# First attention of a two-attention kernel: GpSimd multiplies the numerators by the inverses and adds the field's part

## The chip, the cores and the metric

The kernel runs on 1 core of one Trainium2 chip. The metric is the device time of one execution in microseconds (us), the median of several runs. Five engines work side by side, each in its own program order: TensorE (PE, with its weight loads as PEld), VectorE (DVE), ScalarE (ACT), GpSimd (POOL) and SyncE (SP, which only issues DMAs here). They wait for each other on semaphores.

## What is computed

Per batch (8 batches of 256 positions and 256 features, 16 heads of 16):

```
# first attention ("A"), L0_cond
attn = softmax(q k^T / sqrt(HD))
mod  = attn * coh[..., None]                      # coh: a sigmoid gate per head and query
mod  = mod / (mod.sum(-1, keepdims=True) + 1e-08)
fa   = softmax(fp @ pe^T)                         # the field: one weight per position and batch
mod  = (1 - 0.21) * mod + 0.21 * fa[:, None, :, None]
out  = (mod @ v) @ Wout.T + bout
# second attention ("B"), L0_attn: causal, on out
scores = where(mask, -inf, q k^T * d**-0.5);  ctx = softmax(scores) @ v
x = x + ctx @ out_proj_w.T + out_proj_b
# then a spectral map of x, folded into one matrix
x = x + ffn(cond2(x))
```

In the field's term fa depends on the query only, so fa times the sum of v over all keys is one product per feature and query.

## The kernel before

The program is one software pipeline, written out by hand. A step s (STEPS, from -1 to 10) has a first half with 16 slots (SCORE_A) and a second half with 12 (SCORE_B). Every engine's block runs through the same steps and slots in its own code, and the order there is the order in which the engine executes; nothing is reordered. In step s the kernel works on four batches at once:

- first half: attention A of batch s (transposed scores scoreT_a, exponentials on ScalarE, weighing of the values, weigh("A")), the scores for the maxima of A of batch s + 1, the projections of A of batch s + 2, and the end of B of batch s - 3 (its output product, leave_out).
- second half: attention B of batch s - 2 (scoreT_b, exponentials, weigh("B")), the scores for the maxima of B of batch s - 1, and between them the normalisation of A of batch s with the projection of B that reads it, project_b(s).

Weighing goes by units of a 128-feature tile and a block of 128 keys; units 0 and 1 of B are the two key blocks of tile 0. The causal mask of B is laid on the exponentials by GpSimd: hide_later_keys (L315) makes 12 masks per batch, number k waits for exponential k and counts seen up by one. weigh("B", b, unit) on TensorE (L1065) waits for seen to reach 4, 6, 10 or 12 of its batch (units 0 to 3). In the second half unit 0 stands in slot 5, unit 1 in slot 7, unit 2 in slot 11.

Normalisation of A on VectorE, normalise_a, comes in pieces, one per slot from slot 2 of the second half on, each behind a maximum (maxima, L679): piece 1 and 2 collect numerators (A["num"]) and sums (A["sums"]); piece 3 multiplies the sums by the gate (L740) and takes reciprocals of one half (A["inv"], L724); piece 4 takes the other half and unpacks the inverses, one per head, to A["den"], one per feature, with a shuffle for each of two tiles (L729); pieces 5 and 6 multiply num by den (L750) and add the field's part, FA times vsum, into A["o"] (L754), tile by tile. The semaphore norm["A"] counts all of these, 14 per batch: at + 10 after the two unpackings, at + 12 when the first tile of A["o"] is written, at + 14 when the second is (O_READY).

project_b (L868) multiplies A["o"] by the folded weights w2qk: slot 7 and 8 for one output and its two tiles, slot 9 and 10 for the other. Within a slot of the second half TensorE's order is: transposed scores (L1045), scores with their mask product (L1010, L1013), then hidden and values_a (slots 2 to 5, L857), weigh("B"), project_b. project_b in slot 9 also waits for store_v_a (L664), by which VectorE frees the bank side[1].

GpSimd's order in a step: remainders, lows and stack_low (L324, L333, L341 and two DMA issues, the split of Q and K into bfloat16 parts), residual (L352), the store of a result and the load of the next residual, then the 12 masks. In steps 0 and 1 there are no masks, because B starts two steps later; in step 7 the work on later batches of A has run out.

Of the kernel before, what the change touches and what calls it, by code (L numbers as in the profile page):

```python
# [13 lines left out]
P = 128  # L14
# [3 lines left out]
KT = E // P  # L18
# [54 lines left out]
def there(batch):  # L73

    return 0 <= batch < NB
# [7 lines left out]
def program(nc, d, out):  # L83
    with ExitStack() as ctx:
# [89 lines left out]
        ecoh = sb("ecoh", [H, S])  # L174
        Gh = sb("Gh", [H, S])
        G = sb("G", [P, S])
        tick = sb("tick", [1, 1])
        xsum = sb("xsum", [P, NB, KT])
        vsum = sb("vsum", [P, KT, NB])
# [39 lines left out]
        hid_mm, hid_sb = sem("hid_mm"), sem("hid_sb")  # L219
        z_mm, z_exp, g_sb = sem("z_mm"), sem("z_exp"), sem("g_sb")  # L220
        g_in = sem("g_in")
        x_sum = sem("x_sum")
        vs_mm, vs_sb = sem("vs_mm"), sem("vs_sb")
        out_mm, res_sb, out_sb = sem("out_mm"), sem("res_sb"), sem("out_sb")
# [67 lines left out]
        @block.gpsimd  # L292
        def _(pool):
            for b in range(2):
                pool.dma_start(x[:, b], d["xT"][b]).then_inc(x_in[b], 16)
            pool.memset(half[:], -0.5).then_inc(consts, 1)
            pool.memset(ones[:], 1.0).then_inc(consts, 1)

            def causal_masks():
                pool.memset(mask[:], 0.0).then_inc(consts, 1)  # L300
                pool.wait_ge(consts, 3)

                pool.affine_select(out=mask[:], in_=mask[:], compare_op=ALU.is_ge, fill=MASKED, base=0,
                                   pattern=[[0, 4], [-1, P]], channel_multiplier=1).then_inc(consts, 1)


            def hide_later_keys(b, k):

                pool.wait_ge(t_exp["B"], SCORE_B * b + k + 1)
                tile, i = k // 6, k % 6  # L310
                if i < 4:
                    block = prob[0][:, i * 2 * S:(i + 1) * 2 * S].rearrange("p (h s) -> p h s", s=S)[:, :, 0:P]
                else:
                    block = prob[1][:, (i - 4) * 4 * P:(i - 3) * 4 * P].rearrange("p (h s) -> p h s", s=P)
                pool.affine_select(out=block, in_=block, compare_op=ALU.is_ge, fill=0.0, base=0,  # L315
                                   pattern=[[0, 2 if i < 4 else 4], [1, P]], channel_multiplier=-1).then_inc(seen, 1)

            def remainders(n, b):

                att = ATT[n]  # L320
                part = att["part"][b % len(att["part"])]
                for c, i in enumerate((1, 0)):
                    pool.wait_ge(high[n], 2 * b + c + 1)
                    pool.tensor_tensor(att["r"][:, i, :], att["f"][:, i, :], part[:, i, 0, :],  # L324
                                       ALU.subtract).then_inc(rest[n], 1)

            def lows(n, b):

                att = ATT[n]
                part = att["part"][b % len(att["part"])]  # L330
                for c, i in enumerate((1, 0)):
                    pool.wait_ge(mid[n], 2 * b + c + 1)
                    pool.tensor_tensor(part[:, i, 2, :], att["r"][:, i, :], part[:, i, 1, :],  # L333
                                       ALU.subtract).then_inc(low[n], 1)

            def stack_low(n, b):

                att = ATT[n]
                pool.wait_ge(low[n], 2 * (b + 1))
                at_least(pool, t_mm[n], SCORES[n] * (b - 1))  # L340
                pool.tensor_tensor(tick[:], half[0:1, :], half[0:1, :], ALU.add)  # L341
                for part, slot, name in STACK:
                    if part == 2:
                        pool.dma_start(att[name][b % 2][slot * HD:(slot + 1) * HD, :, :],
                                       att["part"][b % len(att["part"])][:, "QK".index(name), part, :]
                                       ).then_inc(low_in[n][b % 2], 16)

            def residual(b):

                pool.wait_ge(xo_in, 16 * (b + 1))  # L350
                for k in range(KT):
                    last_add = pool.tensor_tensor(xres[:, k, :], xres[:, k, :], bias_bc[:], ALU.add)  # L352
                last_add.then_inc(res_sb, 1)

            def store(b):

                pool.wait_ge(out_sb, b + 1)
                pool.dma_start(out[b], ybuf[:]).then_inc(y_out, 16)

            pool.wait_ge(consts, 2)  # L360
            remainders("A", 0)
            lows("A", 0)
            stack_low("A", 0)
            for b in range(2, NB):
                pool.dma_start(x[:, b], d["xT"][b]).then_inc(x_in[b], 16)
            causal_masks()
            pool.wait_ge(dve_set, 5)
            pool.tensor_tensor(fst[:, 4:5], fst[:, 3:4], half[0:NB, :], ALU.pow).then_inc(pool_set, 1)
            remainders("A", 1)
            lows("A", 1)  # L370
            for s in STEPS:
                if there(s - 1):
                    remainders("B", s - 1)
                if there(s - 3):
                    if s == 3:
                        pool.wait_ge(cp_set, 20)
                    residual(s - 3)
                if there(s - 1):
                    lows("B", s - 1)
                    stack_low("B", s - 1)  # L380
                if s >= 0 and there(s + 2):
                    remainders("A", s + 2)
                    lows("A", s + 2)
                if there(s + 2):
                    stack_low("A", s + 2)
                if there(s - 3):
                    store(s - 3)
                if there(s - 2):
                    pool.dma_start(xres[:], d["xo"][s - 2]).then_inc(xo_in, 16)
                if there(s - 2):  # L390
                    for k in range(SCORE_B):
                        hide_later_keys(s - 2, k)
                if s == -1:
                    pool.wait_ge(dve_set, 13)
                    pool.tensor_tensor(qn[:, 2:3], qn[:, 0:1], half[:], ALU.pow).then_inc(pool_set, 1)
                    pool.tensor_tensor(qn[:, 3:4], qn[:, 1:2], half[:], ALU.pow).then_inc(pool_set, 1)
            pool.wait_ge(y_out, 16 * NB)
# [151 lines left out]
        def _(dve):  # L549
# [182 lines left out]
            def normalise_a(b, piece):  # L732

                at = NORM["A"] * b
                if piece < 3:
                    read_weighed("A", b, piece)
                if piece == 3:
                    dve.wait_ge(norm["A"], at + 5)
                    dve.wait_ge(g_in, 16 * (b + 1))
                    dve.tensor_tensor(A["sums"][:], G[:], A["sums"][:], ALU.mult).then_inc(norm["A"], 1)  # L740
                    invert("A", b, 0, at + 6)
                if piece == 4:
                    invert("A", b, 1, at + 6)
                    unpack("A", 0, at + 8)
                    unpack("A", 1, at + 8)
                if piece > 4:
                    k = piece - 5
                    cols = slice(k * S, (k + 1) * S)
                    dve.wait_ge(norm["A"], at + 9 + k)
                    dve.tensor_tensor(A["num"][:, cols], A["num"][:, cols], A["den"][:, cols], ALU.mult).then_inc(norm["A"], 1)  # L750
                    dve.wait_ge(norm["A"], at + 11 + 2 * k)
                    dve.wait_ge(vs_sb, 1)
                    at_least(dve, v_mm["B"], b)
                    dve.scalar_tensor_tensor(A["o"][:, k, :], FA[:, b, :], vsum[:, k, b:b + 1],  # L754
                                             A["num"][:, cols], ALU.mult, ALU.add).then_inc(norm["A"], 1)


            def normalise_b(b, piece):
# [27 lines left out]
            for s in STEPS:  # L786
# [33 lines left out]
                for k in range(SCORE_B):  # L820
                    if there(s - 1):
                        if k < 4:
                            maxima("B", s - 1, k, slice(4 * k, 4 * k + 4), P, 0)
                        else:
                            maxima("B", s - 1, k, slice(2 * k - 8, 2 * k - 6), S, 1)
                    if k == 2 and there(s + 1):
                        store_max("A", s + 1)
                    if there(s) and 1 < k < 8:
                        normalise_a(s, k - 1)
                    if k == 8 and there(s + 1):  # L830
                        store_v_a(s + 1)
                    if there(s - 2):
                        if k == 10:
                            normalise_b(s - 2, 0)
# [516 lines left out]
```

## Time and profile before

| What | Value |
| --- | --- |
| Time, median of 3 runs (lowest to highest) | 455.98 us (455.18 to 457.17) |
| Time of the profiled execution, and its span | 456.31 us, 454.6 us |
| Mean granted TensorE clock over the span | 0.926 of full speed |
| Instructions counted by the profile | 7781 |
| Length of a steady step | 40.84 us |

The time of an execution is a little more than its span, which goes from the first instruction to the last. A profile of an engine's busy share says how much of the span its instructions filled; matmuls are pipelined, so a busy TensorE is not one at its peak. The granted clock is what a throttle let through, as a share of 2.4 GHz. L12 is line 12 of the kernel before.

### The profile page before, as it was taken

Reading aid. Unit: us, or ns where it says so; the run is one execution under the profiler, and the core shown is the slowest. Engines: PE = TensorE matmul, PEld = TensorE weight load, DVE = VectorE, ACT = ScalarE, POOL = GpSimd, SP = SyncE. Lnnn points to the kernel's source line nnn. Section 1 sums busy time; section 2 is a strip of 40 time slices with the busy share of each in tenths; the row PEclk is TensorE's granted clock in tenths of the full one; section 3 lists DMA queues with packets and bytes.
Section 4 is the critical chain, followed back from the end, with each engine's and each line's share of the span. In section 5 each row is a group of like instructions: output and inputs, shape, how many; then the busy total and the mean of one; then the engine's idle time right before and its main releaser. Section 6 shows DMA issues by size and latency. Waiting matters only on the chain.

```text
span 454.6 us, 7781 instructions
## 1 busy us (share of the span) xinstructions
PE 382.3 (84%) x2930; PEld 261.6 (58%) x2930; DVE 290.3 (64%) x593; ACT 220.4 (48%) x446; POOL 168.4 (37%) x259
## 2 busy tenths in 40 slices
PE   3893989898997998999899899989898988567762
PEld 3661457585664656677666667765565545344441
DVE  2046578663587569688877968787796466537140
ACT  1610004722842774875577477658456754234330
POOL 1742000511431452736264454527044342614330
PEclk9995559999998999999999999999999998959786
DMA  7998022190985969486594949467510910940100
GB/s 217 294 215 130 9 40 21 29 112 3 136 104 56 115 81 121 63 92 110 78 112 53 161 54 115 74 118 88 65 50 22 130 50 1 115 71 3 48 0 23
DMA packets 33788, 38.39 MB, mean 84 GB/s; under 512 B 7240, under 2 KB 29256, under 8 KB 33752
## 3 DMA queue, kind: packets, MB, share of 16 engines
q1 hardware_dynamic: 30296, 27.42, 43.6%
q0 software_dynamic: 3456, 10.49, 12.2%
q8 instruction: 23, 0.38, 0.4%
q14 instruction: 13, 0.11, 0.1%
HBM read 9.25 MB, written 2.10 MB: 25 GB/s over the span
## 4 chain that ended last, share of the span: by engine, by line
PE 55%; DVE 17%; SPq 8%; DMA 7%; issue 5%; ACT 5%; POOL 1%; ACTq 0%; DVEq 0%
PE side L868 12%; PE weighed L1065 8%; PE score L997 5%; PE scoreT L1027 5%; PE side L979 5%; PE side L857 4%; DVE nmaxB L679 4%; SPq L247 4%; DMA QA<-partA 4%; DMA QB<-partB 3%; SPq L237 3%; PE scoreT L1045 3%; PE score L857 3%; PE score L1013 3%; DVE invA L724 3%
## 5 line engine op out<-in xcount | busy, mean ns | idle before, releaser
L437 ACT ACTIVATE prob<-scoreT 128x512 f32<-128x512 f32 x224 | 131.0, 600 | 151.1 <-PE scoreT L1045 81.6
L679 DVE TENSOR_REDUCE nmaxA<-score 128x2 f32<-128x512 f32 x128 | 85.5, 684 | 48.8 <-PE score L997 47.8
L679 DVE TENSOR_REDUCE nmaxB<-score 128x2 f32<-128x512 f32 (+1 forms) x96 | 65.2, 683 | 33.2 <-PE score L1013 32.3
L315 POOL TENSOR_SCALAR_AFFINE_SELECT prob<-prob 128x256 f32<-128x256 f32 (+1 forms) x96 | 45.7, 485 | 83.3 <-ACT prob L437 81.9
L997 PE MATMUL score<-KA,QA 96*128 96x256 bf16 x256 | 52.0, 289 | 10.4 <-DMA QA<-partA 6.6
L1027 PE MATMUL scoreT<-QA,KA 98*128 98x256 bf16 x256 | 48.9, 274 | 4.3 <-ACT prob L437 3.6
L1045 PE MATMUL scoreT<-QB,KB 98*128 98x256 bf16 (+1 forms) x256 | 38.8, 257 | 11.3 <-DMA QB<-partB 8.8
L868 PE MATMUL side<-oA,w2qk 128*128 128x256 f32 x128 | 36.3, 411 | 10.7 <-DVE oA L754 10.5
L324 POOL TENSOR_TENSOR rA<-fA,partA 128x512 f32<-128x512 f32 x16 | 18.5, 1156 | 57.6 <-ACT partA L423 57.6
L1013 PE MATMUL score<-KB,QB 96*128 96x128 bf16 (+1 forms) x256 | 38.4, 253 | 0.0
L1027 PEld LDWEIGHTS scoreT<-QA,KA 98*128 98x128 bf16 x256 | 21.7, 98 | 29.0 <-issue 10.5
L1045 PEld LDWEIGHTS scoreT<-QB,KB 98*128 98x128 bf16 x256 | 20.9, 101 | 27.6 <-DMA QB<-partB 9.4
L997 PEld LDWEIGHTS score<-KA,QA 96*128 96x128 bf16 x256 | 23.9, 100 | 21.2 <-DVE nmaxA L679 7.8
L1065 PE MATMUL weighed<-prob,VA 128*32 128x256 f32 x512 | 34.3, 385 | 1.1 <-ACT prob L437 1.0
L868 PE MATMUL side<-x,w_wqk 128*128 128x256 f32 x128 | 33.6, 396 | 1.0 <-DMA w_wqk<-wqk_in 1.0
L868 PEld LDWEIGHTS side<-oA,w2qk 128*128 128x128 f32 x128 | 23.7, 204 | 16.6 <-issue 12.2
L1010 PE MATMUL score<-mask,identb 128*128 128x256 bf16 (+1 forms) x96 | 31.2, 325 | 2.1 <-DVE nmaxB L679 1.7
L1065 PE MATMUL weighed<-prob,VB 128*32 128x128 f32 (+1 forms) x512 | 29.3, 351 | 1.0 <-POOL prob L315 0.8
L324 POOL TENSOR_TENSOR rB<-fB,partB 128x512 f32<-128x512 f32 x16 | 18.3, 1157 | 27.8 <-ACT partB L423 27.8
L1013 PEld LDWEIGHTS score<-KB,QB 96*128 96x128 bf16 x256 | 23.6, 102 | 7.5 <-issue 1.4
L868 PEld LDWEIGHTS side<-x,w_wqk 128*128 128x128 f32 x128 | 23.5, 200 | 4.1 <-DMA w_wqk<-wqk_in 1.1
L333 POOL TENSOR_TENSOR partA<-rA,partA 128x512 bf16<-128x512 f32 x16 | 18.4, 1157 | 19.1 <-ACT partA L432 19.1
(174 smaller groups left out, 609.9 us busy)
## 6 DMA issues: line engine op xcount, KB each, us to landing
KA<-partA SPq DMA_DIRECT2D x40, 128.0 KB, 6.8
QA<-partA SPq DMA_DIRECT2D x40, 128.0 KB, 7.0
KB<-partB SPq DMA_DIRECT2D x40, 128.0 KB, 5.3
QB<-partB SPq DMA_DIRECT2D x40, 128.0 KB, 5.6
x<-xT_in POOLq DMA_DIRECT2D x8, 256.0 KB, 11.2
xres<-xo_in POOLq DMA_DIRECT2D x8, 256.0 KB, 7.2
y_out_dram<-ybuf POOLq DMA_DIRECT2D x8, 256.0 KB, 5.1
QA<-partA POOLq DMA_DIRECT2D x8, 128.0 KB, 4.8
```

The lines of the kernel that those rows point to most:

```text
L315: pool.affine_select(out=block, in_=block, compare_op=ALU.is_ge, fill=0.0, base=0, pattern=[[0, 2 if i < 4 else 4], [1, P]], channel_multi ...
L324: pool.tensor_tensor(att["r"][:, i, :], att["f"][:, i, :], part[:, i, 0, :], ALU.subtract).then_inc(rest[n], 1)
L437: act.activation(prob[unit % 2][:, at:at + 2 * S], scoreT[k % 2][:], ACT.Exp, scale=SCALE).then_inc(t_exp[n], 1)
L679: dve.tensor_reduce(to, score[k % 2][:].rearrange("p (h s) -> p h s", s=cols), AX.X, ALU.max, negate=True).then_inc(s_max[n], 1)
L857: m = pe.matmul(ps, lhsT, rhs, start=i == 0, stop=i == len(terms) - 1)
L868: mm = pe.matmul(ps[:, m * S:(m + 1) * S], weights[:, k, i * E + m * P:i * E + (m + 1) * P], src[:, k, :], start=k == 0 and m == 0, stop=k ...
L997: mm = pe.matmul(score[k % 2][:, i * S:(i + 1) * S], A["Q"][b % 2][0:SHIFT, h, cut(tile)], A["K"][b % 2][0:SHIFT, h, :], start=True, stop= ...
L1010: pe.matmul(ps[:].rearrange("p (h s) -> p h s", h=n)[:, :, cols - P:cols], identb[:], mask[:, 0:n, :], start=True, stop=False, skip_group_ ...
L1013: mm = pe.matmul(ps[:, i * cols:(i + 1) * cols], B["Q"][b % 2][0:SHIFT, h, cut(tile)], B["K"][b % 2][0:SHIFT, h, 0:cols], start=False, sto ...
L1027: mm = pe.matmul(scoreT[k % 2][:, i * S:(i + 1) * S], A["K"][b % 2][0:KDIM, h, cut(unit % KT)], A["Q"][b % 2][0:KDIM, h, :], start=True, s ...
L1045: mm = pe.matmul(ps[:, i * cols:(i + 1) * cols], B["K"][b % 2][0:KDIM, h, cut(keys)], B["Q"][b % 2][0:KDIM, h, S - cols:S], start=True, st ...
L1065: mm = pe.matmul(weighed[tile][32 * g:32 * g + 32, (i + 1) * S - cols:(i + 1) * S], v[b % len(v)][:, keys, tile * PAIRS + g, HD * i:HD * i ...
```

## The change

VectorE's pieces 5 and 6 go: normalise_a ends with the unpacking of the inverses. GpSimd gets two functions. field_part(b) makes FA times vsum for both tiles into a new buffer field and counts a new semaphore fields; it waits for the field and the sums of v, both made once at the start, and for the previous batch's 14 counts of norm["A"]. attended(b, k) waits for both unpackings, multiplies num by den, and adds field into A["o"] for tile k, with the same counts of norm["A"] as before. In GpSimd's loop over the masks field_part stands after mask 1, attended for tile 0 after mask 3 and for tile 1 after mask 4. TensorE's, ScalarE's and SyncE's code is unchanged.

```diff
@@ program @@
+        field = sb("field", [P, KT * S])
+        fields = sem("fields")
@@ gpsimd @@
+            def attended(b, k):
+
+                cols, at = slice(k * S, (k + 1) * S), NORM["A"] * b
+                pool.wait_ge(norm["A"], at + 10)
+                pool.tensor_tensor(A["num"][:, cols], A["num"][:, cols], A["den"][:, cols], ALU.mult).then_inc(norm["A"], 1)
+                at_least(pool, v_mm["B"], b)
+                pool.wait_ge(fields, b + 1)
+                pool.wait_ge(norm["A"], at + 11 + 2 * k)
+                pool.tensor_tensor(A["o"][:, k, :], field[:, cols], A["num"][:, cols], ALU.add).then_inc(norm["A"], 1)
+
+            def field_part(b):
+
+                pool.wait_ge(vs_sb, 1)
+                pool.wait_ge(cp_set, 11)
+                at_least(pool, norm["A"], NORM["A"] * b)
+                for k in range(KT):
+                    c = pool.tensor_scalar(field[:, k * S:(k + 1) * S], FA[:, b, :], vsum[:, k, b:b + 1], None, ALU.mult)
+                c.then_inc(fields, 1)
...
-                if there(s - 2):
-                    for k in range(SCORE_B):
+                for k in range(SCORE_B):
+                    if there(s - 2):
                         hide_later_keys(s - 2, k)
+                    if there(s) and k == 1:
+                        field_part(s)
+                    if there(s) and k in (3, 4):
+                        attended(s, k - 3)
@@ vector, normalise_a @@
-                if piece > 4:
-                    k = piece - 5
-                    cols = slice(k * S, (k + 1) * S)
-                    dve.wait_ge(norm["A"], at + 9 + k)
-                    dve.tensor_tensor(A["num"][:, cols], A["num"][:, cols], A["den"][:, cols], ALU.mult).then_inc(norm["A"], 1)
-                    dve.wait_ge(norm["A"], at + 11 + 2 * k)
-                    dve.wait_ge(vs_sb, 1)
-                    at_least(dve, v_mm["B"], b)
-                    dve.scalar_tensor_tensor(A["o"][:, k, :], FA[:, b, :], vsum[:, k, b:b + 1],
-                                             A["num"][:, cols], ALU.mult, ALU.add).then_inc(norm["A"], 1)
@@ vector, second half @@
-                    if there(s) and 1 < k < 8:
+                    if there(s) and 1 < k < 6:
                         normalise_a(s, k - 1)
```

GpSimd in the second half of step 2, before: the load of the residual, twelve masks in a row, then the next step's first remainder.

```order
L389 DMA xres<-xo_in 128x512
L315 AFFINE_SELECT prob0<-prob0 128x2x128 [waits t_expB] x4
L315 AFFINE_SELECT prob1<-prob1 128x512 [waits t_expB] x2
L315 AFFINE_SELECT prob0<-prob0 128x2x128 [waits t_expB] x4
L315 AFFINE_SELECT prob1<-prob1 128x512 [waits t_expB] x2
L324 TENSOR_TENSOR rB<-fB,partB0 128x512 [waits highB] x2
```

The masks stand without anything between them. GpSimd at the same place after the change (masks are L317 there):

```order
L410 DMA xres<-xo_in 128x512
L317 AFFINE_SELECT prob0<-prob0 128x2x128 [waits t_expB] x2
L366 TENSOR_SCALAR field<-FA,vsum 128x256 [waits normA,cp_set,vs_sb]
L366 TENSOR_SCALAR field<-FA,vsum 128x256
L317 AFFINE_SELECT prob0<-prob0 128x2x128 [waits t_expB] x2
L354 TENSOR_TENSOR numA<-numA,denA 128x256 [waits normA]
L358 TENSOR_TENSOR oA<-field,numA 128x256 [waits normA,fields,v_mmB]
L317 AFFINE_SELECT prob1<-prob1 128x512 [waits t_expB]
L354 TENSOR_TENSOR numA<-numA,denA 128x256 [waits normA]
L358 TENSOR_TENSOR oA<-field,numA 128x256 [waits normA,fields,v_mmB]
L317 AFFINE_SELECT prob1<-prob1 128x512 [waits t_expB]
L317 AFFINE_SELECT prob0<-prob0 128x2x128 [waits t_expB] x4
```

Six operations of normalisation now stand among the first six masks, and masks 4 and 5 (the two on prob1) have come behind operations that wait for norm["A"].

VectorE in the second half of step 3, before, from the second reciprocal on:

```order
L724 RECIPROCAL invA<-sumsA 128x128 [waits normA]
L729 STREAM_SHUFFLE denA<-invA 128x256 [waits normA] x2
L679 TENSOR_REDUCE nmaxB<-score0 128x2 [waits s_mmB]
L750 TENSOR_TENSOR numA<-numA,denA 128x256 [waits normA]
L754 SCALAR_TENSOR_TENSOR oA<-FA,vsum,numA 128x256 [waits v_mmB,vs_sb,normA]
L679 TENSOR_REDUCE nmaxB<-score1 128x2 [waits s_mmB]
L750 TENSOR_TENSOR numA<-numA,denA 128x256 [waits normA]
L754 SCALAR_TENSOR_TENSOR oA<-FA,vsum,numA 128x256 [waits v_mmB,vs_sb,normA]
L679 TENSOR_REDUCE nmaxB<-score0 128x2 [waits s_mmB]
```

Each maximum is followed by one pair for a tile of A["o"]. VectorE at the same place after the change:

```order
L749 RECIPROCAL invA<-sumsA 128x128 [waits normA]
L754 STREAM_SHUFFLE denA<-invA 128x256 [waits normA] x2
L704 TENSOR_REDUCE nmaxB<-score0 128x2 [waits s_mmB]
L704 TENSOR_REDUCE nmaxB<-score1 128x2 [waits s_mmB]
L704 TENSOR_REDUCE nmaxB<-score0 128x2 [waits s_mmB]
```

The two pairs between the maxima have left; what stood behind them has moved up.

TensorE, whose order the change leaves as it was, in slot 7 of the second half of step 2 (lines of the kernel after; weighed0<-prob1 is unit 1 of B):

```order
L1060 MATMUL scoreT1<-QB0,KB0 128x256 [waits t_expB]
L1060 MATMUL scoreT1<-QB0,KB0 128x256
L1025 MATMUL score1<-mask,identb 128x2x128 [waits s_maxB]
L1028 MATMUL score1<-KB1,QB1 128x256 x2
L1080 MATMUL weighed0<-prob1,VB0 32x128 [waits seen]
L1080 MATMUL weighed0<-prob1,VB0 32x128 x7
L883 MATMUL side0<-oA,w2qk 128x256 [waits normA,hid_sb]
```

Nothing moved here: unit 1 of B, which waits for the masks, stands ahead of the product that reads A["o"].

## Rows read from the trace of the kernel before

**Rows 1.** The page, busy us, share of the span and instructions of each engine.

```profile
PE 382.3 (84%) x2930; PEld 261.6 (58%) x2930; DVE 290.3 (64%) x593; ACT 220.4 (48%) x446; POOL 168.4 (37%) x259
```

**Rows 2.** One step: stretch, length, TensorE busy (instructions), granted clock, DMA share, GB/s.

```profile
207.40:248.24 40.84, 39.34 (x348) 1.00 0.71 95
```

**Rows 3.** TensorE's waits: line, waited for, us in total, times, longest.

```profile
PE side L868 <- DVE oA L754: 10.5, 7, 2.7
```

**Rows 4.** Chain of waits in step 4: start us, us, what.

```profile
216.56 0.86 DVE invA L724
...
219.97 1.10 PE side L868 x4
```

**Rows 5.** VectorE's timeline, step 4: start us, us, engine, line, operation [idle before].

```profile
214.39 0.64 DVE L740 TENSOR_TENSOR sumsA<-G,sumsA 128x256 f32<-128x256 f32 x1
...
217.80 0.44 DVE L729 STREAM_SHUFFLE denA<-invA 128x256 f32<-128x256 f32 x1
...
219.34 0.48 DVE L754 SCALAR_TENSOR_TENSOR oA<-FA,vsum,numA 128x256 f32<-128x256 f32 x1
...
220.34 0.41 DVE L750 TENSOR_TENSOR numA<-numA,denA 128x256 f32<-128x256 f32 x1
```

**Rows 6.** TensorE's timeline, step 4; the last row is of its weight loads.

```profile
215.97 1.07 PE L1065 MATMUL weighed<-prob,VB 128*32 128x256 f32 x16
...
218.18 0.65 PE L1065 MATMUL weighed<-prob,VB 128*32 128x128 f32 x16
219.97 1.10 PE L868 MATMUL side<-oA,w2qk 128*128 128x256 f32 x4 [1.14 <-DVE oA L754]
...
223.06 0.51 PEld L868 LDWEIGHTS side<-oA,w2qk 128*128 128x128 f32 x3 [0.31 <-DVE VA L664]
```

**Rows 7.** Timelines of GpSimd (masks 3, 4, 5) and ScalarE (exponential 5), step 4.

```profile
212.53 0.41 POOL L315 TENSOR_SCALAR_AFFINE_SELECT prob<-prob 128x256 f32<-128x256 f32 x1 [0.44 <-ACT prob L437]
214.12 0.64 POOL L315 TENSOR_SCALAR_AFFINE_SELECT prob<-prob 128x512 f32<-128x512 f32 x1 [1.18 <-ACT prob L437]
215.54 0.64 POOL L315 TENSOR_SCALAR_AFFINE_SELECT prob<-prob 128x512 f32<-128x512 f32 x1 [0.79 <-ACT prob L437]
...
214.88 0.60 ACT L437 ACTIVATE prob<-scoreT 128x512 f32<-128x512 f32 x1
```

**Rows 8.** GpSimd: L352 by group (busy us, mean ns), then two rows of its timeline.

```profile
L352 POOL TENSOR_TENSOR xres<-xres,bias_bc 128x256 f32<-128x256 f32 x16 | 11.9, 762 | 0.0
...
207.19 1.16 POOL L333 TENSOR_TENSOR partA<-rA,partA 128x512 bf16<-128x512 f32 x1 [1.64 <-ACT partA L432]
208.42 0.19 POOL L341 TENSOR_TENSOR tick<-half 1x1 f32<-1x1 f32 x1
```

**Rows 9.** Stretches of steps 1 and 7, columns as in rows 2.

```profile
141.00:146.00 5.00, 5.00 (x20) 0.66 0.15 14
376.00:382.00 6.00, 4.76 (x19) 0.72 0.00 0
```

**Rows 10.** Timelines of VectorE and TensorE, step 1.

```profile
135.12 0.40 DVE L740 TENSOR_TENSOR sumsA<-G,sumsA 128x256 f32<-128x256 f32 x1
...
138.29 0.43 DVE L729 STREAM_SHUFFLE denA<-invA 128x256 f32<-128x256 f32 x1
...
140.30 1.10 PE L868 MATMUL side<-oA,w2qk 128*128 128x256 f32 x4 [2.68 <-DVE oA L754]
...
141.66 2.03 PE L868 MATMUL side<-oA,w2qk 128*128 128x256 f32 x4
```

**Rows 11.** Timelines of VectorE and TensorE, step 7.

```profile
375.23 0.43 DVE L729 STREAM_SHUFFLE denA<-invA 128x256 f32<-128x256 f32 x1
...
377.24 2.03 PE L868 MATMUL side<-oA,w2qk 128*128 128x256 f32 x4 [2.11 <-DVE oA L754]
```

**Rows 12.** Timelines of VectorE and TensorE, step 0.

```profile
94.66 0.44 DVE L729 STREAM_SHUFFLE denA<-invA 128x256 f32<-128x256 f32 x1
...
96.96 2.75 PE L868 MATMUL side<-oA,w2qk 128*128 128x256 f32 x12
```

## The prediction

> **What bounds the kernel now.** I read the page's busy shares first [rows 1]: TensorE is busy 84% of the span, VectorE 64%, GpSimd 37%. A share is a mean over stages, so the next view is the busy time of one steady step [rows 2]: of 40.84 us TensorE works 39.34, so only 1.5 us of a step are free on it, and no more than that can be given back when it is made to wait longer. The list of waits says where most of the 1.5 us goes [rows 3]: 10.5 us in 7 waits of L868 (project_b) for VectorE's L754, the instruction that writes A["o"]. The chain of waits agrees [rows 4]: in this step it runs on VectorE through the second invA at 216.56 and enters TensorE at 219.97 with L868. So the kernel is TensorE in its fixed order, plus one place per step, slots 7 to 9 of the second half, where TensorE waits for what normalise_a makes. The change rewrites exactly that place.
>
> The timelines of that place in step 4: VectorE ends its second unpacking at 217.80 + 0.44 = 218.24, runs a maximum, then L750 and L754; oA's first tile is there at 219.34 + 0.48 = 219.82 [rows 5]. TensorE begins the weighing of unit 1 (L1065) at 218.18 and L868 at 219.97, 0.15 after the tile [rows 6]. GpSimd masks probabilities as the exponentials come; the last two masks that unit 1 needs, masks 4 and 5, start at 214.12 and 215.54 [rows 7].
>
> **The change part by part.**
> Removed from VectorE: 16 multiplications of 0.41 us and 16 L754 of 0.48, 14.2 us [rows 5]. In a steady step they stand behind the unpacking, with one maximum ahead of each pair, and VectorE's next work after them is a maximum of scores that TensorE writes only behind its own wait. I count the relief itself at nothing: TensorE's order hides it.
>
> Added to GpSimd: two field products, two multiplications and two additions per batch. The trace has no GpSimd multiplication, but L352 is an operation of the same engine, shape and type with two inputs: 0.76 us [rows 8]. I take 0.76 for each moved operation, its nearest row. The bounds are 0.58 (half of L333's 1.16 for twice the elements) and 0.89 (twice the mean of VectorE's 0.41 and 0.48). The Trainium skill (GPSIMD Engine Reference, section 3.1 Elementwise — side-by-side cycle accounting) speaks against the move: it states that a two-input addition of 2048 elements takes GpSimd 1.96 times as long as VectorE. The rows here give 1.6 to 1.9 times; by the page's factor each would be an estimated 0.87 us and the sum some 2.6 us higher.
>
> The field products have one tensor input: between 0.41 (a mask of that size, [rows 7]) and 0.76 us each, so 0.8 to 1.5 us between masks 1 and 2. Their cover: mask 3 ends at 212.53 + 0.41 = 212.94, and TensorE takes unit 0, which needs it, at 215.97, 3 us later [rows 6, 7]. Cost zero; uncovered they would cost up to 1.5 us a step, 9 in all. Their waits (cp_set, vs_sb, the previous batch's count in norm) are met long before.
>
> The new wait is the point. attended(s, 0) stands after mask 3 and attended(s, 1) after mask 4, in one in-order queue, and each waits for the unpacked inverses (norm at + 10). Masks 4 and 5 are queued behind it. TensorE's unit 1 needs six masks (seen at 12 b + 6), and in TensorE's order unit 1 stands ahead of L868. Before, mask 5 had ended at 215.54 + 0.64 = 216.18, 2 us ahead of its use. Now, in step 4:
> The unpacking ends at 218.24. L740 took 0.64 there, beside mask 4, and 0.40 in step 1, where no mask runs [rows 5, 10]; with mask 4 held back I take 0.24 off: 218.00. The Trainium skill (SBUF — State Buffer, Who interferes with whom) names a lock: a VectorE instruction with two SBUF inputs and a GpSimd instruction that reads SBUF shut each other out. The two rows agree with it; by a trace in which the 0.24 stayed, the sum would be 1.2 us higher.
> A signal to GpSimd costs 0.06 (exponential done at 214.88 + 0.60, mask at 215.54), a wait on its own last result 0.07 (L333 done at 208.35, L341 at 208.42) [rows 7, 8]. Then multiply 0.76, own signal 0.07, add 0.76, mask 0.64, multiply 0.76, 0.07, add 0.76, mask 0.64: 4.46 us. With a signal of 0.06 at either end TensorE sees mask 5 at 218.00 + 0.06 + 4.46 + 0.06 = 222.58. Unit 1 takes 0.65 [rows 6], so L868 starts at 223.23 and not at 219.97: 3.26 us later. oA is long there by then: the old wait is gone, and a longer one stands ahead of it.
> Steps 2 to 6 are alike: 5 x 3.26 = 16.3 us. Step 7 by its own rows [rows 11]: 375.23 + 0.43, then 0.06 + 4.46 + 0.06 + 0.65 gives 380.89 against 377.24: 3.65 us.
>
> Steps 0 and 1 have no masks. Step 1 [rows 10]: the unpacking ends at 138.29 + 0.43 = 138.72, oA's first tile at 138.72 + 0.06 + 1.59 = 140.37 and L868 at 140.52 against 140.30; the second tile 1.59 later at 141.96, with the signal 142.11 against L868's 141.66: 0.45 us in all. Step 0 [rows 12]: the first tile lands at 94.66 + 0.44 + 0.06 + 1.59 = 96.75, in time for 96.96; the second at 98.34, with the signal 98.49, where TensorE wants it about 97.88 (a third of 2.75 behind 96.96): 0.61 us.
>
> **The clock.** In step 1 TensorE stood still before L868 at 140.30 for 2.68 us, by that row. From 141 to 146 its mean granted clock was 0.66: 3.4 of the 5 us at 0.50, that is 1.2 instead of 2.4 GHz, so 1.7 us of work lost. Step 7 waits 2.11 us and has 0.72 over 6 us, again 3.4 us slow; L868's four matmuls took 2.03 there against 1.10 in step 4 [rows 6, 9, 10, 11]. The steady step, whose wait is some 1.1, shows 1.00 throughout [rows 2]. In the new order TensorE stands still in steps 2 to 6 from about 218.2 to 222.58, 4.4 us, longer than either. I take one slow stretch of 1.7 us per step, less the 0.31 for which its weight load waits at 223.06 for VectorE's VA [rows 6], which a slower TensorE would not: 1.4 x 5 = 7.0 us. Bounds: 0 (the slow time falls wholly into the wait) and 3.4 a step (twice as long). Steps 1 and 7 have paid already.
>
> **The sum.** 16.3 + 3.65 + 0.45 + 0.61 + 7.0 = 28.0 us. The profiled execution took 456.31 us (span 454.6), within 0.1% of the median 455.98; I add to its own time: 484.3 us, 6.1% more.
>
> **The rivals.**
> No clock loss: the slow stretch falls into the wait; 456.3 + 21.0 = 477.3. For it: 4.4 us leave room, if the clock falls early in them. Against: in steps 1 and 7 the slow time came behind the wait.
> Slow stretch twice as long: 1.7 x 5 = 8.5 more, 492.8. For it: the standstill is longer than in step 1. The field products uncovered would give about as much (9).
> Absorbed: TensorE waits for mask 5, but the step gives it back. It can give back 1.5 us at most [rows 2]. For no change mask 5 would have to be there by 219.3 (219.97 less unit 1's 0.65), 1.3 us behind the inverses, in which not two of the six operations fit.
> Faster: VectorE's queue is the true limit, and the 14.2 us taken from it come off the end: 442. For it: VectorE is 64% busy, and TensorE's largest wait names it. It decides only if unit 1 goes at 218.18 as before, that is if masks 4 and 5 aren't held behind attended; and even then oA's first tile lands at 218.00 + 0.06 + 1.59 = 219.65, 0.17 us ahead of now. Both queues run in order, so I hold it very unlikely.
>
> **How the numbers follow.** Forecast (wait and one slow stretch) 0.70; no clock loss, 477.3, 0.12; longer stretch or uncovered fields, 493, 0.08; a smaller loss through shorter GpSimd operations or give-back, about 468, 0.04; no change 0.02; faster, 442, 0.04. Operations of 0.58 take 4 x 0.18 x 6 = 4.3 us off, of 0.89 add 3.1. The range that should hold 8 in 10 runs from 474 (no clock loss and somewhat shorter operations) to 492 (most of a second slow stretch). About 0.5% is what a measurement of this kernel can tell from no change: faster by more than that 0.04, within it 0.02, slower 0.94.
>
> **What would show it.** Right: in steps 2 to 7 the weighing of unit 1 waits some 4 us for GpSimd's mask 5, the waits of L868 for oA are gone there, GpSimd's multiplications and additions take about 0.76, masks 4 and 5 stand behind them, a step lasts about 40.84 + 3.26 + 1.4 = 45.5 us, and the granted clock is 0.50 for some 3 us of each. Wrong: unit 1 still starts right behind the scores ahead of it, or the step stays near 41 us with TensorE's idle time moved elsewhere, or the clock stays at 1.00 (then 477).

## The result and the profile after

The kernel after takes 487.61 us (median of 4 runs, 486.7 to 491.72) against 455.58 before (4 runs, 454.43 to 457.17): a ratio of 1.074, 95% interval 1.070 to 1.078. The forecast was 484.3 us, 474 to 492. The profiled execution has a span of 484.9 us, 30.3 more than before.

One label first: the stretch from 207 to 248 us, which the text ahead and the prediction call step 4, is step 3 by the loop's count (the first step with a store). The numbers and the count of steady steps (2 to 6) aren't touched by that. Below it is step 3.

The page's busy shares after, to be read against [rows 1]:

```profile
PE 395.6 (82%) x2922; PEld 269.5 (56%) x2930; DVE 275.7 (57%) x561; ACT 220.3 (45%) x446; POOL 204.6 (42%) x307
```

VectorE has 14.6 us less to do and GpSimd 36.2 more. TensorE is busy 13.3 us longer with the same matmuls, which is the first sign of a slower clock. TensorE's waits (line, waited for, us in total, times, longest), against [rows 3]:

```profile
PE weighed L1080 <- POOL prob L317: 28.3, 9, 5.6
...
PE side L883 <- POOL oA L358: 3.3, 2, 3.0
```

The 10.5 us of waiting for A["o"] are down to 3.3, in steps 0 and 1 only. In their place stands a wait of L1080 for GpSimd's masks, 28.3 us. Of these, 27.0 are unit 1 of B in steps 2 to 7: 4.27 to 4.29 us each in steps 2 to 6, and the longest, 5.6, in step 7. The timeline of TensorE in step 3 shows where, against [rows 6]:

```profile
222.92 0.27 PE L1025 MATMUL score<-mask,identb 128*128 128x256 bf16 x1
223.03 0.38 PE L1028 MATMUL score<-KB,QB 96*128 96x256 bf16 x2
227.69 0.65 PE L1080 MATMUL weighed<-prob,VB 128*32 128x128 f32 x16 [4.27 <-POOL prob L317]
228.26 2.07 PE L883 MATMUL side<-oA,w2qk 128*128 128x256 f32 x4
230.13 0.63 PE L1060 MATMUL scoreT<-QB,KB 98*128 98x256 bf16 x2
```

Unit 1 starts after 4.27 us of standstill behind its scores, and the L883 that follows it runs at half speed (2.07). GpSimd in the same stretch, against [rows 7]:

```profile
216.89 1.83 POOL L366 TENSOR_SCALAR field<-FA,vsum 128x256 f32<-128x256 f32 x2
218.68 0.76 POOL L317 TENSOR_SCALAR_AFFINE_SELECT prob<-prob 128x256 f32<-128x256 f32 x2
223.27 0.72 POOL L354 TENSOR_TENSOR numA<-numA,denA 128x256 f32<-128x256 f32 x1 [3.83 <-DVE denA L754]
224.16 0.72 POOL L358 TENSOR_TENSOR oA<-field,numA 128x256 f32<-128x256 f32 x1 [0.17 <-POOL numA L354]
224.83 0.63 POOL L317 TENSOR_SCALAR_AFFINE_SELECT prob<-prob 128x512 f32<-128x512 f32 x1
225.44 0.72 POOL L354 TENSOR_TENSOR numA<-numA,denA 128x256 f32<-128x256 f32 x1
226.33 0.72 POOL L358 TENSOR_TENSOR oA<-field,numA 128x256 f32<-128x256 f32 x1 [0.17 <-POOL numA L354]
227.00 1.35 POOL L317 TENSOR_SCALAR_AFFINE_SELECT prob<-prob 128x512 f32<-128x512 f32 x3
```

GpSimd has masks 0 to 3 done at 219.44, 1.7 us ahead of unit 0, and then idles 3.83 us in front of the first multiplication, with mask 4 behind it, whose exponential was long there. Mask 5 is the first of the three at 227.00; TensorE goes on at 227.69. VectorE's gate product took 0.41 and not 0.64, as [rows 5] against [rows 10] had suggested:

```profile
219.56 0.41 DVE L765 TENSOR_TENSOR sumsA<-G,sumsA 128x256 f32<-128x256 f32 x1
```

The granted clock (fifth column) around the standstill of steps 2 to 7, in stretches of 8 us; the columns are those of [rows 2], which had 1.00:

```profile
179.00:187.00 8.00, 6.02 (x31) 0.59 0.10 9
226.00:234.00 8.00, 6.31 (x42) 0.79 0.17 16
272.00:280.00 8.00, 6.84 (x36) 0.57 0.07 7
318.00:326.00 8.00, 6.14 (x39) 0.79 0.11 11
365.00:373.00 8.00, 6.63 (x37) 0.59 0.00 0
406.00:414.00 8.00, 6.87 (x38) 0.59 0.01 2
```

A mean of 0.79 over 8 us is 3.4 us at 0.50, one of 0.57 to 0.59 is 6.6 to 6.9: the standstill is followed by one slow stretch in steps 3 and 5 and by twice as much in steps 2, 4, 6 and 7. Its length doesn't tell them apart: steps 2 to 6 stand still alike, to 0.02 us.

### The profile page after: what moved, and what is told of

It reads as the page before. It is cut to its first block, busy times and chain, and to the rows that moved or that the text cites. A ratio compares the mean times of both kernels' runs of the same rounds, so it can differ in the third digit from the quotient of the medians.

```text
span 484.9 us, 7797 instructions
## 1 busy us (share of the span) xinstructions
PE 395.6 (82%) x2922; PEld 269.5 (56%) x2930; DVE 275.7 (57%) x561; ACT 220.3 (45%) x446; POOL 204.6 (42%) x307
## 3 DMA queue, kind: packets, MB, share of 16 engines
q0 software_dynamic: 3456, 10.49, 11.5%
## 4 chain that ended last, share of the span: by engine, by line
PE 51%; DVE 17%; SPq 7%; POOL 7%; DMA 6%; issue 6%; ACT 5%; POOLq 0%; ACTq 0%; DVEq 0%
PE side L883 12%; PE weighed L1080 8%; PE score L1012 5%; PE scoreT L1042 5%; PE side L994 4%; SPq L249 4%; PE scoreT L1060 3%; PE side L872 3%; PE score L1028 3%; DMA QA<-partA 3%; DVE nmaxB L704 3%; SPq L239 3%; DMA QB<-partB 3%; DVE invA L749 3%; POOL prob L317 2%
## 5 line engine op out<-in xcount | busy, mean ns | idle before, releaser
L704 DVE TENSOR_REDUCE nmaxA<-score 128x2 f32<-128x512 f32 x128 | 85.6, 685 | 46.6 <-PE score L1012 45.6
L704 DVE TENSOR_REDUCE nmaxB<-score 128x2 f32<-128x512 f32 (+1 forms) x96 | 64.7, 684 | 77.8 <-PE score L1028 77.3
L317 POOL TENSOR_SCALAR_AFFINE_SELECT prob<-prob 128x256 f32<-128x256 f32 (+1 forms) x96 | 44.9, 482 | 61.3 <-ACT prob L462 60.9
L1080 PE MATMUL weighed<-prob,VB 128*32 128x128 f32 (+1 forms) x512 | 30.2, 359 | 28.5 <-POOL prob L317 28.3
L1060 PE MATMUL scoreT<-QB,KB 98*128 98x256 bf16 (+1 forms) x256 | 41.0, 268 | 10.7 <-DMA QB<-partB 8.4
L883 PE MATMUL side<-oA,w2qk 128*128 128x256 f32 x128 | 44.5, 482 | 3.3 <-POOL oA L358 3.3
L1028 PE MATMUL score<-KB,QB 96*128 96x128 bf16 (+1 forms) x256 | 39.8, 260 | 1.2 <-DVE nmaxA L704 0.7
L1060 PEld LDWEIGHTS scoreT<-QB,KB 98*128 98x128 bf16 x256 | 22.0, 106 | 29.2 <-issue 9.2
L1080 PEld LDWEIGHTS weighed<-prob,VB 128*32 128x32 f32 x512 | 13.9, 117 | 40.3 <-POOL prob L317 32.5
L1080 PE MATMUL weighed<-prob,VA 128*32 128x256 f32 x512 | 34.7, 389 | 1.1 <-ACT prob L462 1.0
L883 PE MATMUL side<-x,w_wqk 128*128 128x256 f32 x128 | 34.2, 401 | 1.2 <-DMA w_wqk<-wqk_in 1.2
L883 PEld LDWEIGHTS side<-oA,w2qk 128*128 128x128 f32 x128 | 28.5, 245 | 10.7 <-issue 5.5
L1025 PE MATMUL score<-mask,identb 128*128 128x256 bf16 (+1 forms) x88 | 28.8, 328 | 1.3 <-DVE nmaxB L704 1.3
L883 PEld LDWEIGHTS side<-x,w_wqk 128*128 128x128 f32 x128 | 23.9, 203 | 4.4 <-DMA w_wqk<-wqk_in 1.3
```

Of the source, the lines that this page charges most:

```text
L704: dve.tensor_reduce(to, score[k % 2][:].rearrange("p (h s) -> p h s", s=cols), AX.X, ALU.max, negate=True).then_inc(s_max[n], 1)
L883: mm = pe.matmul(ps[:, m * S:(m + 1) * S], weights[:, k, i * E + m * P:i * E + (m + 1) * P], src[:, k, :], start=k == 0 and m == 0, stop=k ...
L1025: pe.matmul(ps[:].rearrange("p (h s) -> p h s", h=n)[:, :, cols - P:cols], identb[:], mask[:, 0:n, :], start=True, stop=False, skip_group_ ...
L1028: mm = pe.matmul(ps[:, i * cols:(i + 1) * cols], B["Q"][b % 2][0:SHIFT, h, cut(tile)], B["K"][b % 2][0:SHIFT, h, 0:cols], start=False, sto ...
L1060: mm = pe.matmul(ps[:, i * cols:(i + 1) * cols], B["K"][b % 2][0:KDIM, h, cut(keys)], B["Q"][b % 2][0:KDIM, h, S - cols:S], start=True, st ...
L1080: mm = pe.matmul(weighed[tile][32 * g:32 * g + 32, (i + 1) * S - cols:(i + 1) * S], v[b % len(v)][:, keys, tile * PAIRS + g, HD * i:HD * i ...
```

## The experiments

Theory: the order in GpSimd's queue (masks 4 and 5 behind the normalisation) makes TensorE stand still, and the standstill brings the clock down. Rivals: GpSimd's arithmetic is too slow wherever it stands; the field products or contention with VectorE cost the time; the slow matmuls are a matter of their own. All ratios are to runs of the kernel before on the same chip.

**E1, both tiles behind mask 5.**

```diff
-                    if there(s) and k in (3, 4):
-                        attended(s, k - 3)
+                    if there(s) and k == 5:
+                        attended(s, 0)
+                        attended(s, 1)
```

> The kernel after, with both tiles' multiplication and addition placed behind mask 5 (not behind masks 3 and 4), so that no mask of units 0 and 1 is queued behind them. Theory (the queue order costs the time): unit 1 starts right behind its scores again, A[o]'s first tile is ready some 1.75 us after the inverses, against 1.58 on VectorE, and the time falls back to 455 to 459 us. Rival (the arithmetic on GpSimd is itself too slow, wherever it stands): TensorE then waits for A[o] instead, and the time stays above 470.

Measured: 458.22 us against 454.05, ratio 1.007 (1.004 to 1.011). The same instructions on the same engines, two of GpSimd's operations moved past each other, and nearly 90% of the loss is gone (32 us become 4). TensorE in step 3:

```profile
219.54 0.65 PE L1081 MATMUL weighed<-prob,VB 128*32 128x128 f32 x16
221.57 1.10 PE L884 MATMUL side<-oA,w2qk 128*128 128x256 f32 x4 [1.38 <-POOL oA L358]
```

Unit 1 follows its scores again, and the wait is back at A["o"], now for GpSimd: 1.38 us where it was 1.14 for VectorE [rows 6]. So what the arithmetic on GpSimd costs at this place is what is left, 0.7% with its interval. The trace has a second, small piece of it: with the field products ahead, masks 3 and 4 come later, and VectorE's gate product beside mask 4 takes 0.74 us in this step, 0.1 more than before.

```profile
215.76 0.74 DVE L766 TENSOR_TENSOR sumsA<-G,sumsA 128x256 f32<-128x256 f32 x1
```

The Trainium skill (SBUF — State Buffer, Who interferes with whom) says that a VectorE instruction with two SBUF inputs and a GpSimd instruction that reads SBUF exclude each other; the three durations of this product, 0.41 with no mask beside it (after), 0.64 (before) and 0.74 (here) beside mask 4, agree with it.

**E2, only tile 1 behind mask 5.**

```diff
-                    if there(s) and k in (3, 4):
-                        attended(s, k - 3)
+                    if there(s) and k in (3, 5):
+                        attended(s, (k - 3) // 2)
```

> The kernel after, with tile 0 left after mask 3 and only tile 1 moved behind mask 5: one multiplication and one addition less ahead of mask 5. Theory: mask 5 comes 1.6 us earlier than after, 6 times, 9.6 us, so 478 us if the clock falls as before, down to 472 if the shorter standstill (2.7 us) has one slow stretch where it now has two. Rival (the place of the masks doesn't matter): 487.

Measured: 471.99 us, ratio 1.038 (1.033 to 1.044): about half of the loss is gone, and the time is at the lower end of the 472 to 478. Unit 1 in step 2 and the clock around steps 2 to 7:

```profile
180.57 0.64 PE L1080 MATMUL weighed<-prob,VB 128*32 128x128 f32 x16 [2.69 <-POOL prob L317]
```

```profile
180.00:186.00 6.00, 5.40 (x46) 1.00 0.20 18
222.00:230.00 8.00, 7.00 (x47) 0.79 0.29 31
266.00:274.00 8.00, 7.15 (x48) 0.79 0.28 30
310.00:318.00 8.00, 7.33 (x68) 1.00 0.21 22
353.00:361.00 8.00, 7.06 (x37) 0.57 0.00 0
392.00:400.00 8.00, 6.25 (x39) 0.64 0.01 2
```

The standstill is 4.27 - 2.69 = 1.58 us shorter, as one multiplication and one addition are worth. Six times that is 9.5 us; the other 6 of the 16 us are left for the clock, and the windows agree: steps 2 and 5 keep 1.00, and the rest have one slow stretch (3 and 4) or about two (6 and 7). Here too the length doesn't decide it, as steps 2 to 6 all stand still for 2.69 or 2.70 us. The loss goes with what is queued ahead of mask 5, tile by tile.

**E3 and E3b, TensorE kept busy in the standstill.** Matmuls of data at hand are put ahead of unit 1 in steps 2 to 7; they fill side[0], which project_b overwrites afterwards.

```diff
+            def filler(b):
...
+                for i in range(16):
+                    pe.matmul(side[0][:, 0:S], w["wqk"][:, 0, 0:P], x[:, b, 0, :], start=True, stop=True)
...
+                    if k == 7 and there(s) and there(s - 2):
+                        filler(s)
                     if there(s - 2) and k in (5, 7, 11):
                         weigh("B", s - 2, {5: 0, 7: 1, 11: 2}[k])
```

> The kernel after, with 16 matmuls (128x256, fp32, some 3.4 us at full clock) put ahead of unit 1 in steps 2 to 7; they write side[0], which project_b overwrites, so they change no value. Theory: the wait for mask 5 stays, but TensorE is busy in it, the granted clock stays at 1.00 there and the slow stretches go: by the slow time that the profile of after shows in steps 2 to 7 some 13 us less, 474 to 476; by the prediction's own clock term 7 us less, 480. Rival (the slow matmuls have another cause than the standstill, or the clock costs nothing): 487 or more.

Measured: 488.97 us, ratio 1.075 (1.069 to 1.082), no better than after, against the expectation. The filler was mis-sized: each of these fp32 matmuls runs as two instructions of 0.22 us.

```profile
177.54 7.07 PE L1072 MATMUL side<-x,w_wqk 128*128 128x256 f32 x32
184.54 0.64 PE L1090 MATMUL weighed<-prob,VB 128*32 128x128 f32 x16
185.12 1.13 PE L883 MATMUL side<-oA,w2qk 128*128 128x256 f32 x4
```

Here L883 takes 1.13 and not 2.0, so the clock was kept; but unit 1 starts 2.6 us after mask 5 was there (181.93), because the filler ended so late. It is 2.6 us in each of steps 2 to 6 and 1.3 in step 7, 14.3 in all, about what the clock had given. E3b is the same with 9 (range(9)).

> As the kernel with 16 filler matmuls, but with 9: each of the 16 took 0.44 us and not 0.22 (two instructions), so that they ran 7.07 us, 2.6 us past mask 5; 9 take some 4.0 us and end before it comes. They write side[0], which project_b overwrites, and change no value. Theory: TensorE is busy in the standstill, the clock stays at 1.00, unit 1 starts at the same place as in the kernel after, and the slow stretches of steps 2 to 7 go: 473 to 477 us. Rival (the clock costs nothing, or something else slows the matmuls): 486 or more.

Measured: 471.9 us, ratio 1.038 (1.033 to 1.042), a little below the 473 to 477. Two of its rows in step 3 and the clock of steps 2 to 7 (the middle four were 1.00 too):

```profile
221.79 4.05 PE L1072 MATMUL side<-x,w_wqk 128*128 128x256 f32 x18
226.25 0.64 PE L1090 MATMUL weighed<-prob,VB 128*32 128x128 f32 x16 [0.42 <-POOL prob L317]
```

```profile
179.00:187.00 8.00, 7.56 (x54) 1.00 0.29 27
...
398.00:406.00 8.00, 7.94 (x76) 1.00 0.01 2
```

Unit 1 waits for the same mask at the same place, and the clock is what differs: 487.6 - 471.9 = 15.7 us is the price of the slow clock in the kernel after. The windows of after say about the same: slow time 6.6 + 3.4 + 6.9 + 3.4 + 6.6 + 6.6 = 33.5 us at half speed is 16.7 lost. The kernel before had lost 1.7 of that in step 7 too [rows 9], and E3b loses none there. So the rest, 471.9 - 454.9 = 17.0 us, is the wait less those 1.7, and not the wait alone.

One slow stretch of the kernel after isn't behind the standstill: 1.7 us are lost between 340 and 345, behind a wait of 1.63 us for a maximum (L704); the mean clock from 341 to 346 is 0.67. The kernel before waits there as long (1.64 us, until 320.29) and stays at 1.00, E3 loses 3.4 us there and E3b nothing. So this stretch doesn't follow the change from kernel to kernel, and some 1.7 of the 15.7 may be due to it.

**E4, only the field's part on GpSimd.** VectorE multiplies as before and adds the finished part.

```diff
-                    if there(s) and k in (3, 4):
-                        attended(s, k - 3)
...
+                    dve.wait_ge(fields, b + 1)
+                    at_least(dve, v_mm["B"], b)
+                    dve.tensor_tensor(A["o"][:, k, :], field[:, cols], A["num"][:, cols], ALU.add).then_inc(norm["A"], 1)
```

> Only one part of the change: GpSimd computes the field's part ahead, between masks 1 and 2, and VectorE multiplies as before and then adds the finished part. Theory: the two field products (0.92 us each in the profile of after) are hidden, masks 2 and 3 are still in time for unit 0, so 455 to 457 us, no change. Rival: the field products hold masks 2 and 3 and with them unit 0, or hold up VectorE, up to 1.8 us a step in 6 steps: 460 to 467.

Measured: 455.17 us, ratio 1.000 (0.996 to 1.004). The field products are hidden, although each takes 0.92 us; only in step 7 does unit 0 wait 0.32 us for mask 3.

**E5 and E6, VectorE's own order in the kernel before.** If TensorE's wait in slot 7 is set by VectorE's order, the cure is there. E5 puts pieces 5 and 6 of normalise_a ahead of the maximum of their slot, E6 pieces 3 to 6.

```diff
                 for k in range(SCORE_B):
+                    if there(s) and k in (6, 7):
+                        normalise_a(s, k - 1)
                     if there(s - 1):
...
-                    if there(s) and 1 < k < 8:
+                    if there(s) and 1 < k < 6:
                         normalise_a(s, k - 1)
```

In E6 the two conditions read 3 < k < 8 and 1 < k < 4.

> The kernel before with one move on VectorE: pieces 5 and 6 (multiplication and field's part of each tile) stand ahead of the maximum of their slot, not behind it. Theory (TensorE's wait for A[o] in slot 7 is what is to be had at this place, and it is VectorE's order that sets it): the first tile comes a maximum (0.6 us) earlier in each of 8 steps, 448 to 451 us. Rival (the maxima that are pushed back hold up TensorE's scores by as much): 454 us, no change.

> As the kernel with pieces 5 and 6 ahead of their maxima, and pieces 3 and 4 (gate, reciprocals, unpacking) too. Theory: the inverses come up to two maxima earlier, TensorE's wait of 1.1 us in slot 7 goes in the steady steps, the long waits of steps 1 and 7 shrink below 1.5 us and keep the clock up: 443 to 448 us. Rival (pushed-back maxima hold up the scores of slots 6 and 7): 450 us or more.

Measured: E5 450.81 us, ratio 0.990 (0.986 to 0.994); E6 448.44 us, ratio 0.985 (0.980 to 0.991), faster than both kernels. E5 shows a wait for A["o"] of 0.62 us in step 3 where 1.14 stood; in E6 it is gone, and TensorE waits for maxima instead:

```profile
216.94 0.28 PE L1012 MATMUL score<-mask,identb 128*128 128x256 bf16 x1 [0.17 <-DVE nmaxB L679]
217.38 0.64 PE L1067 MATMUL weighed<-prob,VB 128*32 128x128 f32 x16
217.95 1.13 PE L870 MATMUL side<-oA,w2qk 128*128 128x256 f32 x4
```

```profile
PE score L1012 <- DVE nmaxB L679: 5.9, 10, 1.7
```

That is the rival's price in part (maxima pushed back). E6 ends just above its 443 to 448; that these waits are the reason is argued, not shown. Of the two slow stretches that it should have removed, that of step 1 is gone, where the wait fell from 2.68 to 0.44 us, and that of step 7 is still there (L870 takes 1.74 us at 373.97).

## Why the prediction came out as it did

The table cuts the three profiles at VectorE's gate product (sumsA<-G), of which each step has one; the forecast is the sum's own terms.

| Stretch, us | before | E3b | after | after less before | forecast |
| --- | --- | --- | --- | --- | --- |
| Steps 0 and 1: product of step 0 to that of step 2 | 81.51 | 82.45 | 82.51 | 1.0 | 0.61 + 0.45 |
| Steps 2 to 6: product of step 2 to that of step 7 | 198.49 | 214.66 | 226.14 | 27.7 | 16.3 + 7.0 |
| Step 7 and the end: from its product on | 82.55 | 82.26 | 85.90 | 3.4 | 3.65 |
| All | 362.55 | 379.37 | 394.55 | 32.0 | 28.0 |

The kernel after reaches the first of these products 1.7 us earlier (90.35 against 92.05), which is why its span is only 30.3 us longer. The last row is near its forecast by luck: in step 7 project_b starts 3.5 us later behind the product in E3b than before (8.72 against 5.19), as forecast, yet the whole stretch there is 0.3 us shorter than before. Part of that is the slow stretch of step 7 (1.7), which E3b hasn't; the other 2 us or so come back behind project_b and weren't taken apart. In the kernel after, the clock of step 7 costs about as much as comes back.

*What bounds the kernel.* Shown. TensorE had 1.5 us of slack in a step and gave nothing back: with the clock held, in E3b, the gate product of step 2 starts at 174.08 and that of step 3 at 218.10, a step of 44.02 us against 40.84, so 3.2 us of new wait came through whole.

*The new wait.* Its place, its releaser and its size were as forecast: standstill 4.27 us in steps 2 to 6 where the working gave 4.4, and 3.2 us a step where it gave 3.26. Inside, two errors cancel: an operation took 0.72 and not 0.76, and a wait on GpSimd's own last result 0.17 and not 0.07. Over steps 2 to 6 the wait is 16.2 us (E3b less before in the table) where 16.3 was forecast. Steps 0 and 1 cost 1.0 us where 1.06 was forecast, though not in the same shares: 0.83 in step 0 and 0.17 in step 1.

*The clock.* This is the term that was mis-sized: "one slow stretch of 1.7 us per step, less the 0.31 [...] 1.4 x 5 = 7.0 us", with steps 1 and 7 having "paid already". In steps 2 to 6 the clock cost 11.5 us (after less E3b in the table). Some 1.6 of them are the stretch at 340: step 5 costs 3.0, step 3 with the same single slow stretch behind the standstill 1.4. The price of one slow stretch was right: step 3, which has one, lasts 45.46 us, as forecast (45.5), 1.4 more than in E3b. The count was wrong: steps 2 and 4 have twice the slow time and cost 2.7 each; step 6 has it too and costs 1.6, as part of it falls within the standstill (mean clock 0.82 from 362.0 to 366.3). Step 7 lost 3.4 us and not the 1.7 of before, where no change was expected. The bound of 3.4 us a step was right, and the middle was taken from two standstills of 2.1 and 2.7 us, which were shorter. The time, 487.6, lies between the forecast and the rival with twice the slow time (492.8), and the 4.0 us that the sum lacks in the table (28.0 against 32.0) are this term, which is 4.5 short in steps 2 to 6. What decides between one slow stretch and two stays open: standstills of the same length brought both.

*The field products.* Costed at nothing, and E4 shows that. Their bounds of 0.41 to 0.76 us were wrong: 0.92. The cover of 3 us held all the same: 1.7 us of it were left in step 3. In step 7 it was used up, and unit 0 waits 0.32 us there.

*VectorE's relief at nothing.* E1 agrees: with over 14 us taken off VectorE and the queue's order mended, it is no faster than before. No run takes the work off VectorE without putting it on GpSimd, so the term isn't measured by itself.

*The rival "faster".* It was to decide only if masks 4 and 5 weren't held behind attended. E1 is that case, and its A["o"] came later and not earlier: from the second unpacking's end (219.73) to L884 (221.57) are 1.84 us, against 1.73 before.

*The page's factor.* The Trainium skill (GPSIMD Engine Reference, section 3.1 Elementwise — side-by-side cycle accounting) puts a two-input addition of 2048 elements at 1.96 times VectorE's time; here, at 256 elements, GpSimd's addition took 0.72 us and VectorE's, in E4, 0.43, which is 1.7 times. The row of the nearest operation was the better source.

## What to carry to other kernels

Before work is moved to a less busy engine, read what is queued behind it there and who waits for that: in this kernel the moved operations cost 0.7% and their place in the queue, with the slow clock behind it, the other 6.6%. The move was nearly free where the waiting operations stood behind what another engine needed soon, and two lines of order decided it. Look also at the order on the engine that is to be relieved: moving four pieces ahead of four maxima, with no work taken away, gave 1.5%.

## What the runs showed of the hardware that was not expected

GpSimd's multiplication by one scalar per partition (L366, one tensor input) took 0.92 us on 128x256 fp32, longer than its two-tensor multiplication or addition of the same size (0.72). GpSimd's addition, which waits for the multiplication just ahead of it on the same engine, starts 0.17 us after its end.

The same standstill doesn't always bring the clock down: 2.69 and 2.70 us left it at 1.00 in steps 2 and 5 of E2 and brought 3.4 us at 0.50 in steps 3 and 4, as the 2.68 us of step 1 did before [rows 9, 10], and 6.9 us in step 6. In the kernel after, 4.27 to 4.29 us brought it down every time, for 3.4 us in two steps and for 6.6 or more in three. The length of a standstill alone doesn't tell its price, so a forecast should carry both.
